# Turning a set's rows ahead of its counts, and unsorting one set by plain scatters, in a token mixer with sorted experts

## The diff under test

- In a sort, the rows of a set's blocks are transposed at 1, 2, 3 and 6 steps after its last sum (4, 5, 6 and 7 before). Three of the four now come before the counts; each now waits for its block's sums. The indirect scatters stay where they were. Logits and counts move from mid step to the end of the step.
- The mixer's output projection moves from the end of its stage 10 to mid step of stage 11, and the ranks of a sort (`sort_rank`) move to the beginning of VectorE's step.
- The first of the two last lists (P, tokens of the first half) is finished otherwise: its gate rows are scattered, 16 indirect DMAs, to a DRAM array `unsorted`, and come back in token order by 4 plain loads; `s` and `x` of this half come by 4 plain loads instead of 16 indirect ones; the product is stored by 4 plain stores instead of 16 indirect ones. The second (Q) keeps its gathers and scatters.
- In the last list VectorE adds the products of its first 11 steps to `cur`; before, GpSimd's accumulating DMAs did that. The last two it added before as well.

For orientation: `after(n)` is the step with the last sum of list n's set, `BY_POOL` is 97, the first step of the last list.

```diff
-JOB_AT = {0: J_W, 1: J_A, 2: J_K, 3: J_V, 4: J_R, 5: J_G, 10: J_S}
+JOB_AT = {0: J_W, 1: J_A, 2: J_K, 3: J_V, 4: J_R, 5: J_G, 11: J_S}
+MID, END = 0, 1
...
-LIST_AT = {n: after(n) + 6 for n in range(SORTS)}
-ROW_AT = {(n, j): after(n) + 4 + j for n in range(SORTS) for j in range(SET)}
+LIST_AT = {n: after(n) + (7 if n == 3 else 6) for n in range(SORTS)}
+ROW_AT = {(n, j): (after(n) + (1, 2, 3, 6)[j], MID if j == 1 else END) for n in range(SORTS) for j in range(SET)}
+SCATTER_AFTER = {(n, j): after(n) + 4 + j for n in range(SORTS) for j in range(SET)}
...
+LAST_P, LAST_Q = SORTS - 2, SORTS - 1
+BY_POOL = first_step(LAST_Q)
+SILU_AT = {(LAST_P, 0): BY_POOL - 4, (LAST_P, 1): BY_POOL, (LAST_P, 2): BY_POOL + 1, (LAST_P, 3): BY_POOL + 2}
+SILU_AT.update({(LAST_Q, j): BY_POOL + items_through(j) + 1 for j in range(SET - 1)})
+IDS_AT = {n: after(n) + 14 for n in (LAST_P, LAST_Q)}
+FINISH_AT = {b: BY_POOL + 9 + b for b in range(SET)}
...
-BANK_TIMES.update({("sort_logits", n, 0): (s, MID) for n, s in SORT_AT.items()})
-BANK_TIMES.update({("counts", n, 0): (s, MID) for n, s in PLACE_AT.items()})
-BANK_TIMES.update({("row", n, j): (s, END) for (n, j), s in ROW_AT.items()})
+BANK_TIMES.update({("sort_logits", n, 0): (s, END) for n, s in SORT_AT.items()})
+BANK_TIMES.update({("counts", n, 0): (s, END) for n, s in PLACE_AT.items()})
+BANK_TIMES.update({("row", n, j): at for (n, j), at in ROW_AT.items()})
...
+        item_added = sem("item_added")
...
+            def load_sx(b):
+
+                sp.wait_ge(x_beside, DMA * NB)
+                sp.wait_ge(s_saved, QDMA * SET)
+                sp.wait_ge(combined, 2 + FIRST_ITEM)
+                sp.wait_ge(p_full, p_job(NB - 1, J_S) + 1)
+                sp.dma_start(sx_place[b], sx_rows[0][block_of(b), :].rearrange("(p t) c -> p t c", t=TPB)).then_inc(sx_loaded[b], DMA)
+
+            def load_unsorted(b):
+
+                for q in range(OUT_PLACES):
+                    sp.wait_ge(row_sent[q], DMA * TPB * len(range(q, SET * (SORTS + 1), OUT_PLACES)))
+                sp.wait_ge(tok_back, SET * SORTS)
+                sp.wait_ge(part_ready, len(JOBS) * NB)
+                sp.dma_start(u_place[b], unsorted[block_of(b), :].rearrange("(p t) d -> p t d", t=TPB)).then_inc(u_loaded[b], DMA)
+
+            def store_block(b):
+
+                sp.wait_ge(u_done, b + 1)
+                sp.dma_start(out[block_of(b), :].rearrange("(p t) d -> p t d", t=TPB), u_place[b]).then_inc(p_stored, DMA)
 
...
+                for b in range(SET):
+                    if s == BY_POOL + 1 + b:
+                        load_sx(b)
+                if s == BY_POOL + 7:
+                    for b in range(SET):
+                        load_unsorted(b)
...
+            def scatter_unsorted(j):
+
+                k = SET * SORTS + j
+                pool.wait_ge(r_empty, bank_job("end", LAST_P, j) + 1)
+                pool.wait_ge(ids_ready, 1)
                 for t in range(TPB):
                     c = j * TPB + t
...
+                    pool.indirect_dma_start(out=unsorted, out_offset=bass.IndirectOffsetOnAxis(ap=id_i[:, 0, c:c + 1], axis=0),
+                                            in_=rows_out[:, k % OUT_PLACES, t, 0:D], in_offset=None,
+                                            bounds_check=SET * BLK - 1).then_inc(row_sent[k % OUT_PLACES], DMA)
...
+            def gather_sx(j):
+
+                if j == 0:
+                    pool.wait_ge(ids_ready, 2)
+                    pool.wait_ge(x_beside, DMA * NB)
+                    pool.wait_ge(s_saved, QDMA * NB)
+                    pool.wait_ge(combined, 2 + FIRST_ITEM)
+                    pool.wait_ge(part_ready, part_no(NB - 1, J_G) + 1)
+                for t in range(TPB):
+                    c = j * TPB + t
+                    pool.indirect_dma_start(out=s_and_x[j][:, t, :], out_offset=None, in_=sx_rows[1],
+                                            in_offset=bass.IndirectOffsetOnAxis(ap=id_i[:, 1, c:c + 1], axis=0),
+                                            bounds_check=SET * BLK - 1).then_inc(gathered[j], DMA)
...
-            for s in range(STEPS - ADDED_BY_DVE):
...
+            for s in range(BY_POOL):
...
-                for n, j in at_step(ROW_AT, s):
+                for n, j in at_step(SCATTER_AFTER, s):
                     scatter_rows(n, j)
-                for n, j in at_step(SILU_AT, s):
-                    pool.wait_ge(row_out, OUT_ORDER.index((n, j)) + 1)
-                    scatter_out(n, j)
-                for n, j in at_step(GATHER_AFTER, s):
-                    gather_sx(n, j)
-            pool.wait_ge(row_out, len(OUT_ORDER))
-            scatter_out(SORTS - 1, SET - 2)
+                if s == SILU_AT[LAST_P, 0] + 1:
+                    scatter_unsorted(0)
+            gather_sx(0)
+            for j in range(1, SET):
+                scatter_unsorted(j)
+            for j in range(1, SET):
+                gather_sx(j)
+            for j in range(SET - 1):
+                pool.wait_ge(row_out, j + 1)
+                scatter_out(j)
             for h in range(2):
                 pool.wait_ge(half_done, h + 1)
-                scatter_out(SORTS - 1, SET - 1, range(2 * h, 2 * h + 2))
+                scatter_out(SET - 1, range(2 * h, 2 * h + 2))
...
+            def take_unsorted(j):
+
+                k = SET * SORTS + j
+                act.wait_ge(row_sent[k % OUT_PLACES], DMA * TPB * (k // OUT_PLACES))
+                act.wait_ge(r_full, bank_job("end", LAST_P, j) + 1)
+                nc.scalar.activation(rows_out[:, k % OUT_PLACES, :, 0:D], rb[:, :].rearrange("p (t d) -> p t d", t=TPB), ACT.Copy,
+                                     scale=0.5).then_inc(r_empty, 1)
...
+            def finish_block(b):
+
+                s_part, x_part = sx_place[b][:, :, 0:D], sx_place[b][:, :, D:2 * D]
+                dve.wait_ge(sx_loaded[b], DMA)
+                dve.wait_ge(u_loaded[b], DMA)
+                nc.vector.tensor_tensor(u_place[b], u_place[b], s_part, ALU.mult).then_inc(u_scaled, 1)
+                dve.wait_ge(u_scaled, b + 1)
+                nc.vector.tensor_tensor(u_place[b], u_place[b], x_part, ALU.add).then_inc(u_done, 1)
...
+            def add_item(s):
+
+                a = s - BY_POOL
+                place = cur[:, SET * BLK:][:, bass.ds(blocks[a] * BLK, BLK)]
+                dve.wait_ge(combined, s + 3)
+                if a > 0:
+                    dve.wait_ge(item_added, a)
+                nc.vector.tensor_tensor(place, place, tmp[:, s % SUMS, :], ALU.add).then_inc(item_added, 1)
...
+                pe.wait_ge(summed, DMA * sums_for(n, j))
...
-                for n in at_step(SORT_AT, s):
-                    sort_logits(n)
-                for n in at_step(PLACE_AT, s):
-                    count_pairs(n)
+                for n in range(SORTS):
+                    if s == after(n) + 11:
+                        load_slots(n)
+                for n, j in at_step(ROW_AT, (s, MID)):
+                    turn_row(n, j)
                 for n, h in at_step(GATES_AT, s):
                     turn_gates(n, h)
                 for n, j in at_step(BACK_MID, s):
                     turn_back(n, j)
-                for n in range(SORTS):
-                    if s == first_step(n) - 2:
-                        load_slots(n)
+                for m, stage in mixers_at(s):
+                    if JOB_AT.get(stage) == J_S:
+                        project(m, J_S)
                 if s < STEPS - 2:
                     down(s)
                 elif s == STEPS - 2:
@@ -1735,14 +1849,18 @@
                 for n in at_step(LOGITS_AT, s):
                     if n > 0:
                         logits(n)
-                for n, j in at_step(ROW_AT, s):
+                for n in at_step(SORT_AT, s):
+                    sort_logits(n)
+                for n in at_step(PLACE_AT, s):
+                    count_pairs(n)
+                for n, j in at_step(ROW_AT, (s, END)):
                     turn_row(n, j)
                 for n, j in at_step(BACK_END, s):
                     turn_back(n, j)
                 for n, j in at_step(SILU_AT, s):
                     turn_end(n, j)
                 for m, stage in mixers_at(s):
-                    if stage in JOB_AT:
+                    if JOB_AT.get(stage) in KINDS:
```

More of the change, by code:

```diff
@@ L48 @@
 KINDS = {J_W: P_W, J_A: P_A, J_K: P_K, J_V: P_V, J_R: P_R, J_G: P_G}
-JOB_AT = {0: J_W, 1: J_A, 2: J_K, 3: J_V, 4: J_R, 5: J_G, 10: J_S}
+JOB_AT = {0: J_W, 1: J_A, 2: J_K, 3: J_V, 4: J_R, 5: J_G, 11: J_S}
+MID, END = 0, 1
+P_ORDER = sorted((MIX_AT[m] + stage, MID if job == J_S else END, m, job) for m in range(NB) for stage, job in JOB_AT.items())
+P_INDEX = {(m, job): i for i, (_, _, m, job) in enumerate(P_ORDER)}
+PART_AT = {(m, job): MIX_AT[m] + (stage - 1 if job == J_S else stage) for m in range(NB) for stage, job in JOB_AT.items()}
+PART_ORDER = sorted(PART_AT, key=lambda key: (PART_AT[key], key[0]))
 BATCHES = [(0, 2), (2, 2), (4, QUADS)]
@@ L109 @@
```

(107 more changed lines are left out.)

38 lines of the change are left out of this document (10 added, 28 removed).

## What the kernel has to compute

```python
def _more_forward(x, Wg, bg, W1, b1, W2, b2):
    cur = x
    for r in range(R):                       # R = 4 rounds, E = 4 experts
        flat = cur.reshape(-1, h)
        logits = flat @ Wg[r] + bg[r]
        vals, idx = jax.lax.top_k(logits, TOPK)          # TOPK = 2
        w = jax.nn.softmax(vals, axis=-1)
        cw = jnp.sum(jax.nn.one_hot(idx, E, dtype=flat.dtype) * w[..., None], axis=1)
        hmid = jax.nn.gelu(jnp.einsum('nh,ehf->enf', flat, W1) + b1[:, None, :])
        y = jnp.einsum('enf,efh->enh', hmid, W2) + b2[:, None, :]
        out = jnp.einsum('ne,enh->nh', cw, y)
        cur = cur + out.reshape(b, s, h)
    return cur

# s: x and the token before it mixed six ways, projected; state = state * decay + u,
# scanned along the sequence; group norm over 16 groups; gate; output projection W_out
xn = _layernorm(x)
s = _L0_attn_ref(xn, ...)
g = _silu(_L0_ffn_ref(xn, ...))
x = x + s * g
```

## Baseline

| | before |
|---|---|
| time, median of 3 runs | 819.65 us (815.34 to 820.96) |
| profiled execution: its time, its span | 822.9 us, 821.1 us |
| PE busy | 729.8 us (89%) |
| VectorE busy | 609.8 us (74%) |
| ScalarE busy | 588.6 us (72%) |
| GpSimd busy | 298.3 us (36%) |
| mean granted TensorE clock | 0.951 |

### Profiler output for the unedited kernel

How to read it: one execution, slowest core, us unless ns; L and a number is a source line. 1 busy time by engine, 2 the same in 40 slices (tenths; PEclk the granted TensorE clock), 3 DMA queues, 4 the chain that set the end, 5 groups by cost and what they waited for, 6 DMA issues and landing times. The chain is left out here.

```text
span 821.1 us, 10986 instructions
## 1 busy us (share of the span) xinstructions
PE 729.8 (89%) x3160; PEld 564.2 (69%) x3160; DVE 609.8 (74%) x1106; ACT 588.6 (72%) x872; POOL 298.3 (36%) x306
## 2 busy tenths in 40 slices
PE   8999988999988989899988999889898958999291
PEld 7778765877766776678756777667675746778180
DVE  7999867797894787869757967968798648685262
ACT  7989765878766778588856878658775737887270
POOL 1122112641114701155112631155111786258664
PEclk9999999999998999999989999989999987999697
DMA  8567953264775898869976799757987787899750
GB/s 254 146 116 184 256 161 88 59 154 78 219 238 165 238 304 245 224 199 280 292 187 199 238 283 264 250 159 244 289 274 214 227 249 222 247 292 327 204 161 32
DMA packets 123536, 173.67 MB, mean 212 GB/s; under 512 B 52078, under 2 KB 73430, under 8 KB 122582
## 3 DMA queue, kind: packets, MB, share of 16 engines
q1 hardware_dynamic: 101670, 130.12, 47.5%
q0 software_dynamic: 21664, 42.73, 26.0%
q10 hardware_dynamic: 144, 0.13, 0.1%
HBM read 47.92 MB, written 14.72 MB: 76 GB/s over the span
## 5 line engine op out<-in xcount | busy, mean ns | idle before, releaser
L1231 DVE TENSOR_TENSOR g_lo<-g,g_hi 128x1024 fp32r<-128x1024 f32 x220 | 266.4, 1222 | 156.3 <-ACT g_hi L815 139.4
L815 ACT ACTIVATE g_hi<-g 128x1024 fp32r<-128x1024 f32 x220 | 233.3, 1061 | 6.4
L809 ACT ACTIVATE g<-h_bank,b_item 128x512 f32<-128x512 f32 x312 | 198.9, 682 | 50.9 <-PE h_bank L1497 45.2
L705 POOL DMA_DIRECT2D cur<-tmp x76 | 69.8, 919 | 288.6 <-DVE tmp L1247 123.3
L1493 PE MATMUL h_bank<-cur_hi,staged 128*128 x312 | 145.1, 465 | 2.9 <-DMA staged<-w_all 2.9
L651 POOL DMA_INDIRECT sorted_rows<-bench,place_i x96 | 113.4, 1181 | 41.8 <-issue 26.4
L1494 PE MATMUL h_bank<-cur_hi,staged 128*128 x312 | 126.0, 404 | 0.0
L1497 PE MATMUL h_bank<-cur_lo,staged 128*128 x312 | 125.4, 402 | 0.0
L1584 PE MATMUL y_bank<-g_hi,staged 128*128 128x512 f32 x304 | 122.6, 403 | 2.4 <-ACT g_hi L815 1.9
L1586 PE MATMUL y_bank<-g_hi,staged 128*128 128x512 f32 x304 | 120.5, 396 | 0.0
L809 ACT ACTIVATE g<-h_bank,b_all 128x512 f32<-128x512 f32 x128 | 81.3, 679 | 11.8 <-PE h_bank L1497 11.4
(11 more groups left out here) (221 smaller groups left out, 1040.8 us busy)
## 6 DMA issues: line engine op xcount, KB each, us to landing
staged<-w_all SPq DMA_DIRECT2D x156, 512.0 KB
cur<-tmp POOLq DMA_DIRECT2D x108, 256.0 KB
cw_b<-sorted_gates SPq DMA_DIRECT2D x78, 256.0 KB
cw_b<-cw_scratch SPq DMA_DIRECT2D x7, 1024.0 KB, 5.6
rows_in<-sorted_rows SPq DMA_DIRECT2D x24, 266.0 KB, 5.4
xn_t<-cur SPq DMA_DIRECT2D x8, 256.0 KB, 6.2
sx_rows<-in_x SPq DMA_DIRECT2D x8, 256.0 KB, 5.9
sx_rows<-bench SPq DMA_DIRECT2D x32, 64.0 KB
```

The source lines that it names most:

```text
L705: pool.dma_start(half[:, bass.ds(blocks[a] * BLK, BLK)], tmp[:, s % SUMS, :], accum_op=ALU.add).then_inc(summed, DMA)
L809: nc.scalar.activation(g[:, gb, ft * BLK:(ft + 1) * BLK], hb[ft][:, :], ACT.Gelu_apprx_tanh, bias=bias_of(s1, ft)).then_inc(gelu_done, 1)
L815: nc.scalar.activation(g_hi[:, gb, h], g[:, gb, h], ACT.Copy).then_inc(g_hi_done, 1)
L1231: nc.vector.tensor_tensor(g_lo[:, gb, h], g[:, gb, h], as_f32(g_hi[:, gb, h]), ALU.subtract).then_inc(g_lo_done, 1)
```

## Expected

TensorE, in fixed order, was taken as the limit of nearly the whole span. From 819.65 us, 25 for silu and 14 for the sorts were taken off: about 780 us, range 766 to 797 us.

## On the chip

The kernel now needs 7.6% less time.

The changed kernel takes 757.04 us (median of 4 runs, 753.9 to 763.23) against 820.31 us for the kernel before beside it (815.34 to 824.42): a ratio of 0.924, with a 95% interval of 0.9157 to 0.9324.

What follows compares the result with a forecast made beforehand.

Steps and rivals of the forecast that it cites:

- Whatever it waits for inside a step is lost: TensorE, limit of nearly the whole span in fixed order: its waits inside a step are lost; touched ones sum to 56.5 us.
- the sum by the lengths of the waits: TensorE's touched waits: 27.8 us silu, 18.5 us VectorE leaving the bank, 5.4 us pairs, 4.8 us last sum.
- Half of the 28.7 us of waits in the sorts would come back as waits for VectorE's splits: Sorts: the new order lifts up to 28.7 us, but VectorE is busy 5.83 of 6 us; 14 us credited.
- The wait for silu is GpSimd's doing: Last lists: 16 fewer indirect DMAs, about 21 us of GpSimd's queue, and sums on VectorE; 25 of 27.8 us credited.
- VectorE's 11 new sums are short and fall where it has room: Last list: VectorE's 11 added sums are short and fall where it has room; no time charged.
- The tail stays: End of the kernel: the last indirect scatters behind the last sum stay; no gain credited.
- The strongest way to the other side: SyncE's queue: unsorted loads delay weights, two 15 us waits, sorts' gain lost: 829 us; slower by over 1%: 0.03.

Runs made afterwards that it cites:

- second execution: Profiled kernel before with only VectorE's sums changed (it adds the last list's first 11 products), so sorts in the old order: 801.09 us, ratio 0.976.

## Afterwards

### Why the prediction was wrong

It forecast 780 us and the time is 757: the direction was right, the size too small by over a third, and the time outside the range. The main cause of the 63 us is that TensorE no longer stands still in its fixed order, neither in the sorts nor for silu, and no longer falls to 1.2 GHz behind its stops in the sorts: 51.4 us less idle and 16.9 us less busy time for the same matmuls, in spans of 821.1 and 752.8 us. By the times, half of it comes from the sorts' order (0.962 when put into the kernel before alone), half from the last two lists (0.960 when the sorts' order alone is undone).

Where the miss lies, the two profiled executions show. A combine is VectorE's instruction at the end of a step, and there are 108 of them before and after. Up to the start of combine 91, behind the waits of all six sorts, the gain is 44.7 us; from there to combine 107, where silu was waited for, 21.1 us; behind it 2.5 us. The forecast had 14 us for the sorts and 25 for silu.

- *"Whatever it waits for inside a step is lost", and the sum by the lengths of the waits.* This step failed, in the sorts. The waits were read rightly, but each was priced at its length, and the low clock behind it was put at nothing, though the clock of the whole span was 0.951. With only the sorts' order changed, TensorE was busy for 580.6 us instead of 596.0 up to combine 91, with as many matmuls, at a mean clock of 0.99 instead of 0.97: 15.3 us, or 13.2 against a second execution with the old order there. The run in which the waits were left and TensorE was only kept busy in them has the sign of it in the times: 0.991, or 7.6 us. Its five steps with a wait of 2.9 to 3.8 us for the counts took 52.1 us instead of 61.4.

```
step                                20     36     49     62     88    sum
before, us                       11.69  14.46  12.68  10.74  11.83   61.4
second trace, old order, us      11.80  15.02  11.85  10.56  11.79   61.0
kept busy in the waits, us       10.15  12.17  10.22   9.35  10.20   52.1
sorts' order alone, us            7.02   7.97   7.70   7.45   7.02   37.2
wait for the counts before, us     3.8    3.4    2.9    3.3    2.9   16.3
```

The last row but one can't be laid beside the others as a price of the wait: with the new order these steps also hold fewer matmuls (153 instead of 184), and others hold more.

- *Half of the 28.7 us of waits in the sorts would come back as waits for VectorE's splits, credited 14 us.* Too little, the smaller part of the miss. With the sorts' order alone, TensorE's idle time up to combine 91 fell by 23.5 us, or 20.9 against the second execution. Its waits for VectorE in the mixer and for the splits rose by 4.2 us (7.2 against 3.0), not by 14. VectorE was busy for 5.83 of 6 us there, but that didn't keep it from catching up; that its busy time was the chain that TensorE stood behind is a reading of the traces, which no run isolates. In the whole change these waits are 11.3 us (7.2 in the mixer, 4.1 for splits) against 3.0. Some of the 44.7 us is no miss of the prediction: 4.9 of them are a step in which the profiled kernel before waited 2.58 us for a sum, 0.36 in another execution of the same order.
- *The wait for silu is GpSimd's doing; 25 of its 27.8 us would go.* Right in mechanism and in its term: 27.8 became 2.6 us. In the profiled executions this was worth 21.1 us from combine 91 to 107 and 2.5 behind it, near the 25 credited, as a wait for weights gave 5.4 back. TensorE's busy time fell by only 1.8 us in this stretch: the clock was 0.58 in step 105 and 0.80 in step 106 before, 1.00 and 0.74 after. With VectorE's sums alone the longer of the two waits is gone and 16 to 20 us are won, and the shorter one stays at 12.0 us. The times of the run without the sorts' order say more than this, 33 us (26 to 40 by its interval); its trace has 18.5 us between combine 91 and 107, and why the rest came ahead of it is only in part known.
- *VectorE's 11 new sums are short and fall where it has room.* Right: 0.69 us each, and from 652 us on TensorE's waits for VectorE's splits are 0.7 us in all.
- *The tail stays.* From the last combine in common (step 107) to the end it took 28.8 us before (821.1 - 792.3) and 26.3 after.
- *The strongest way to the other side: the unsorted loads hold up the weights in SyncE's queue.* This happened, once and for 5.5 us instead of twice 15: SyncE waited 4.8 us for the last scatter, and TensorE then lacked weights, at a clock of 0.74. With the loads one step later, step 106 took 6.43 us instead of 12.91. The sum of this way, 829 us, doesn't follow from its terms: 780.65 us with two waits of 15 us and the 14 us of the sorts given back is about 825.

The output projection's new place, of which the prediction said nothing, is worth nothing that can be measured in the times (0.927 without it, 0.924 with it).

### What to carry to other kernels

Price a stop of TensorE by its own length and by the longer matmuls behind it, and take both over a stretch in which the work is the same, as a single step can gain by work that moved elsewhere. Here 28.7 us of short waits in the sorts were worth 34 to 39 us, 13 to 15 of them shorter matmuls. Where an in-order engine has small jobs that share one bank, put first those whose inputs are long there (the rows), and last those that wait for another engine's chain (the counts). And when one wait goes, look up what the engine then reaches earlier: the sorts' order alone ran 5 us deeper into GpSimd's queue, and the plain loads that freed that queue held up the weights in SyncE's.

### What the runs showed of the hardware

The low clock behind equal waits isn't the same in each execution. In the change without the sorts' order the waits for the counts sum to the same 18.5 us as before, but in step 62 the granted clock was 1.00 where the kernel before had 0.84, and the step took 9.35 us instead of 10.74; steps 36 and 49 had 0.86 in place of 0.76 and 0.73, step 88 had 1.00 in place of 0.86, and step 20 had it the other way round, 0.73 in place of 0.85. With only VectorE's sums in the last list changed, step 49 had 0.86 where before had 0.73, behind the same wait of 2.9 us. Windows of step 62, without the sorts' order, and before:

```profile
438.40:447.80 9.40, 7.29 (x36) 1.00 0.62 191
```

```profile
442.30:453.10 10.80, 8.72 (x37) 0.84 0.57 167
```

So a part of such a gain falls out differently from run to run, and one profile's step times can be off by a microsecond or two for each wait, and by five where the wait itself differs, as in step 59. The cause of the difference wasn't looked for.
